# Joined multiplications, sums four pieces behind, and one transposed set of single weights

### What does this kernel compute?

```python
e = jnp.stack([tbl_0[ids[:, 0]], ..., tbl_31[ids[:, 31]]], axis=1)   # 512 x 32 x 64
p = inputs[:, ids_x, :]
q = inputs[:, ids_y, :]
pw = jnp.einsum('bpi,pij->bpj', p, w)
out = jnp.einsum('bpj,bpj->bp', pw, q)
...
h = jnp.concatenate([z, dense_ctx], axis=1)
h = jnp.maximum(h @ W_top1 + b_top1, 0.0)
h = jnp.maximum(h @ W_top2 + b_top2, 0.0)
y = h @ W_top3
```

### What was edited?

Sums are issued four pieces behind instead of one item behind (two entries), with a ring of 16 products instead of 12. Where the two banks of a piece are neighbours and it is no "left" item, one VectorE multiplication takes both, and `gathered` has its dimensions reordered for it. Both banks of a piece are waited for before its first matmul. The single weights of every second field are loaded apart, transposed on TensorE at the start and copied once, so that their product is taken with the roles of the two fields exchanged and the copy `e_moved` goes. The order model counts the last eight pieces as items instead of five, and the row sums of the second half are transposed ahead of the last item.

```diff
-PRODUCT_RING = 12
+PRODUCT_RING = 16
 ROW_RING = 12
 GATHER_RING = 16
 SUM_BATCH = 8
-SUM_LAG = 2
+
+SUM_LAG = 4
 REDUCE_LAG = 2
 
-LAST_ITEMS = 5
+LAST_ITEMS = 8
...
-                runs.append([pair(2 * m - 2 + 2 * odd, 2 * m - 1 + 2 * odd), 1, 0, 32 * (q + odd) + r + 1, odd])
-                empty.append((q + odd, r))
+                runs.append([pair(2 * m - 2 + 2 * odd, 2 * m - 1 + 2 * odd), 1, 0, 32 * (q + odd) + r + 1 - odd, odd])
+                empty.append((q + odd, r + odd))
...
-        freed.append(run("act", done, EVACUATE * (1 + taken % 2)))
+        freed.append(run("act", done, EVACUATE))
...
-        for _ in range(2):
+
+        if (len(freed) - SLOTS) % SLOTS == SLOTS - 1 or step[0] == "item" and ITEMS[step[2]][0] == "left":
             times.append(run("dve", done, PRODUCT))
-            freed.append(times[-1])
-
-    due = [0]
+            times.append(run("dve", done, PRODUCT))
+        else:
+            times += [run("dve", done, PRODUCTS)] * 2
+        freed.extend(times[-2:])
...
-        while 2 * items - SUM_LAG - summed >= SUM_BATCH:
+        done_items.append(items)
+        while 2 * done_items[max(0, placed - SUM_LAG)] - summed >= SUM_BATCH:
...
-    while len(who) < 2 * duos:
-        reduce_next()
-    steps += dense
-    steps += [("rows_z", 1)] + [("dense_1_rows", 1, n) for n in range(N1 // P)]
+        if len(who) == 2 * UNITS and not rows_z and items >= 2 * len(ITEMS) - 2:
+            steps += dense + [("rows_z", 1)]
+            rows_z = True
+    assert rows_z
+    steps += [("dense_1_rows", 1, n) for n in range(N1 // P)]
...
+    def both_at_once(s):
+
+        return slot_at[s, 0] % SLOTS < SLOTS - 1 and not (s[0] == "item" and ITEMS[s[2]][0] == "left")
...
-        gathered = sb("gathered", [P, GATHER_RING, TILES, 2, EMBED])
+        gathered = sb("gathered", [P, TILES, GATHER_RING, 2, EMBED])
...
-        e_moved = sb("e_moved", [P, 2, HALF])
...
+        single_raw = rows[:, 0:2, :, :, :].rearrange("p u t j l -> p (u t j l)").rearrange(
+            "p (g o k) -> p g o k", g=MS // 2, o=2)
...
-            act.wait_ge(singles_cleared, 1)
+            act.wait_ge(singles_cleared, 3)
             for m in range(MS):
                 i = 2 * m
-                act.dma_start(single_weights[64 * (m % 2):64 * (m % 2) + 64, m // 2, 1, :], w[pair(i, i + 1), :, :]
-                              ).then_inc(singles_loaded, 16)
+                to = single_raw if m % 2 else single_weights
+                act.dma_start(to[0:64, m // 2, 1, :], w[pair(i, i + 1), :, :]).then_inc(singles_loaded, 16)
...
+            act.wait_ge(slot_filled, 1)
+            nc.scalar.activation(single_weights[64:128, :, 0, :],
+                                 slots[64:128, 0, :].rearrange("p (g k) -> p g k", g=MS // 2), ACT.Copy
+                                 ).then_inc(singles_turned, 1)
...
-                    last = nc.scalar.activation(e_pairs[:, m, HALF * h:HALF * h + HALF], slot(s)[:, 0:HALF], ACT.Copy)
-                    if m % 2:
-                        x = MS * h + m
-                        if x >= 5:
-
-                            wait_filled(act, ("item", (x - 4) // MS, ITEMS.index(("left", (x - 4) % MS))), 1)
-                        last = nc.scalar.activation(e_moved[64:128, x // 2 % 2, :], slot(s)[0:64, 0:HALF], ACT.Copy)
-                    last.then_inc(fields_ready, 1)
+                    nc.scalar.activation(e_pairs[:, m, HALF * h:HALF * h + HALF], slot(s)[:, 0:HALF], ACT.Copy
+                                         ).then_inc(fields_ready, 1)
...
-                    fields = of[:, m:m + 1, :].broadcast_to((P, 2, HALF))
-                    for odd in range(2):
-                        e = entry(s, odd)
-                        if e >= PRODUCT_RING:
-                            dve.wait_ge(products_summed, e - PRODUCT_RING + 1)
-                        wait_filled(dve, s, odd)
-                        nc.vector.tensor_tensor(
-                            products[:, e % PRODUCT_RING, :].rearrange("p (c b) -> p c b", c=2),
-                            slot(s, odd).rearrange("p (c b) -> p c b", c=2),
-                            of[:, m - 1:m + 1, :] if what == "left" and not odd else fields, ALU.mult
-                        ).then_inc(products_ready, 1)
+                    e = entry(s, 0)
+                    if e >= PRODUCT_RING:
+                        dve.wait_ge(products_summed, e - PRODUCT_RING + 2)
+                    to = products[:, e % PRODUCT_RING:e % PRODUCT_RING + 2, :].rearrange(
+                        "p o (c b) -> p (o c) b", c=2)
+                    if both_at_once(s):
+                        wait_filled(dve, s, 1)
+                        nc.vector.tensor_tensor(to, both_slots(s).rearrange("p o (c b) -> p (o c) b", c=2),
+                                                of[:, m:m + 1, :].broadcast_to((P, 4, HALF)), ALU.mult
+                                                ).then_inc(products_ready, 1)
+                    else:
+                        for odd in range(2):
+                            wait_filled(dve, s, odd)
+                            nc.vector.tensor_tensor(
+                                to[:, 2 * odd:2 * odd + 2, :], slot(s, odd).rearrange("p (c b) -> p c b", c=2),
+                                of[:, m - 1:m + 1, :] if what == "left" and not odd else
+                                of[:, m:m + 1, :].broadcast_to((P, 2, HALF)), ALU.mult).then_inc(products_ready, 1)
...
-                    fields = gathered[:, 2 * g:2 * g + 2, :, :, :].rearrange("p s t f k -> p t s (f k)")
-                    for odd in range(2):
-                        u = unit(s, odd)
-                        if u >= ROW_RING:
-                            who = REDUCERS[u - ROW_RING]
-                            dve.wait_ge(rows_reduced[who], reduced_by(who, u - ROW_RING) + 1)
-                        wait_filled(dve, s, odd)
+                    fields = gathered[:, :, 2 * g:2 * g + 2, :, :].rearrange("p t s f k -> p t (s f k)")
+                    u = unit(s, 0)
+                    if u >= ROW_RING:
+                        for odd in range(2):
+                            who = REDUCERS[u + odd - ROW_RING]
+                            dve.wait_ge(rows_reduced[who], reduced_by(who, u + odd - ROW_RING) + 1)
+                    to = rows[:, u % ROW_RING:u % ROW_RING + 2, :, :, :].rearrange("p o t j l -> p o t (j l)")
+                    if both_at_once(s):
+                        wait_filled(dve, s, 1)
                         nc.vector.tensor_tensor(
-                            rows[:, u % ROW_RING, :, :, :].rearrange("p t (s f) k -> p t s (f k)", s=2),
-                            slot(s, odd).rearrange("p (t s k) -> p t s k", t=TILES, s=2), fields, ALU.mult
+                            to, both_slots(s).rearrange("p o (t k) -> p o t k", t=TILES),
+                            fields.unsqueeze(1).broadcast_to((P, 2, TILES, 4 * EMBED)), ALU.mult
                         ).then_inc(products_ready, 1)
+                    else:
+                        for odd in range(2):
+                            wait_filled(dve, s, odd)
+                            nc.vector.tensor_tensor(
+                                to[:, odd, :, :], slot(s, odd).rearrange("p (t k) -> p t k", t=TILES), fields, ALU.mult
+                            ).then_inc(products_ready, 1)
...
+            pe.wait_ge(singles_loaded, 16 * MS)
+            for g in range(MS // 2):
+                last = nc.tensor.transpose(slots[:, 0, EMBED * g:EMBED * g + EMBED],
+                                           single_raw[0:64, g, :, :].rearrange("k o l -> k (o l)"),
+                                           identity[0:64, 0:64])
+            last.then_inc(slot_filled, 1)
...
                     for odd in range(2):
                         free_slot(slot_at[s, odd])
+                    for odd in range(2):
                         block(s, odd, 0, pair_weights(4 * v + odd, 2 * m), of[64 * odd:64 * odd + 64, 2 * v, :])
...
-                    for odd, single in enumerate((of[0:64, :], e_moved[64:128, x // 2 % 2, :])):
+                    second = e_pairs[64:128, m, HALF * h:HALF * h + HALF]
+                    for odd, single in enumerate((of[0:64, :], second)):
...
+                    for odd in range(2):
+                        free_slot(slot_at[s, odd])
                     for t in range(TILES):
                         for odd in range(2):
                             i, half = 2 * a + odd, 64 * odd
-                            if t == 0:
-                                free_slot(slot_at[s, odd])
```

More of the change, by code:

```diff
@@ L41 @@
 PRODUCT = 0.6
+PRODUCTS = 1.14
 SUM = 0.215
@@ L156, in schedule @@
     now = {"pe": 0.0, "dve": 0.0, "act": 0.0, "pool": GATHERS_END}
-    freed, made, unit_made = [0.0] * SLOTS, [], []
+    freed, made, unit_made = [0.0] * (SLOTS + 1), [], []
     taken = items = duos = summed = cleared = placed = 0
-    turn = 0.0
+    turn, rows_z = 0.0, False
```

(45 more changed lines are left out.)

### Where does the old version spend its time?

The page is one execution under the profiler, slowest core; times in us unless marked ns, Lnnn a source line. Parts: engine busy times, 40 slices in busy tenths (PEclk is TensorE's granted clock), DMA queues, the critical chain, the costliest instruction groups (busy, mean ns, idle before and its releaser), DMA issues.

```text
span 248.9 us, 5448 instructions
## 1 busy us (share of the span) xinstructions
PE 211.9 (85%) x1496; PEld 141.9 (57%) x1496; DVE 183.8 (74%) x323; ACT 165.7 (67%) x1232; POOL 151.8 (61%) x217
## 2 busy tenths in 40 slices
PE   0118798699999989899998969999899999969886
PEld 0004454476575857557573836658586666834663
DVE  4004246499999999999999796859959699996410
ACT  0030111185989999899999691989939999991021
POOL 4777777777777777777777777713727634740000
PEclk9999999889999999999999999999999999997999
DMA  4999989983213211111111111100000000000000
GB/s 77 181 178 209 205 184 200 211 189 67 54 38 94 50 33 26 26 30 26 28 29 26 29 29 26 29 12 0 3 1 3 3 1 3 0 1 3 0 0 0
DMA packets 40922, 14.35 MB, mean 58 GB/s; under 512 B 37820, under 2 KB 38332, under 8 KB 40893
## 3 DMA queue, kind: packets, MB, share of 16 engines
q1 hardware_dynamic: 33916, 9.51, 20.8%
q0 software_dynamic: 4096, 4.20, 8.8%
q10 hardware_dynamic: 2880, 0.30, 1.1%
HBM read 14.00 MB, written 0.00 MB: 56 GB/s over the span
## 4 chain that ended last, share of the span: by engine, by line
PE 30%; DVE 29%; issue 21%; POOL 12%; ACT 4%; DMA 3%; DVEq 0%; ACTq 0%
DVE rows L565 14%; POOL gathered L435 12%; DVE products L549 10%; PE z_ps L704 7%; PE slots L676 7%; PE slots L625 6%; DVE row_sums L572 4%; PE slots L728 3%; PE slots L734 3%; ACT rows L491 2%; PE slots L743 2%; DMA gathered<-in_tbl,ids_sb 2%; DMA ids_sb<-in_ids 1%; PE slots L639 1%; PE slots L751 1%
## 5 line engine op out<-in xcount | busy, mean ns | idle before, releaser
L491 ACT ACTIVATE rows<-rows 128x64 f32<-128x64 f32 x584 | 139.7, 242 | 11.8 <-DVE rows L565 11.7
L435 POOL DMA_INDIRECT gathered<-in_tbl,ids_sb x128 | 121.0, 945 | 40.1 <-issue 36.6
L549 DVE TENSOR_TENSOR products<-slots,e_pairs 128x512 f32<-128x512 f32 x128 | 81.2, 680 | 39.9 <-PE slots L625 33.5
L491 ACT ACTIVATION_READ_ACCUMULATOR rows<-rows 128x1 f32 x584 | 110.0, 188 | 0.0
L565 DVE TENSOR_TENSOR rows<-slots,gathered 128x512 f32<-128x512 f32 x128 | 80.8, 680 | 9.0 <-PE slots L676 8.2
L625 PE MATMUL slots<-e_pairs,weights 64*128 64x256 f32 x448 | 75.8, 415 | 1.6 <-ACT e_moved L483 0.9
L676 PE MATMUL slots<-weights,e_pairs 64*128 64x256 f32 x512 | 73.7, 393 | 2.9 <-DVE rows L565 1.6
L676 PEld LDWEIGHTS slots<-weights,e_pairs 64*128 64x128 f32 x512 | 52.7, 189 | 16.4 <-issue 7.5
L625 PEld LDWEIGHTS slots<-e_pairs,weights 64*128 64x128 f32 x448 | 49.5, 197 | 17.4 <-issue 8.0
L450 POOL TENSOR_TENSOR rows<-rows 128x256 f32<-128x256 f32 (+4 forms) x70 | 27.7, 396 | 28.5 <-DVE rows L565 24.1
L704 PE MATMUL z_ps<-products,selector 128*32 128x512 f32 x256 | 31.7, 613 | 7.7 <-DVE products L549 7.6
(11 more groups left out here) (35 smaller groups left out, 64.7 us busy)
## 6 DMA issues: line engine op xcount, KB each, us to landing
weights<-in_L_rec_w SPq DMA_DIRECT2D x48, 128.0 KB
gathered<-in_tbl,ids_sb POOLq DMA_INDIRECT x128, 2.5
weights<-in_L_rec_w SPq DMA_DIRECT2D x10, 64.0 KB
weights<-in_L_rec_w SPq DMA_DIRECT2D x6, 96.0 KB
w_sb<-in_W_top SPq DMA_DIRECT2D x1, 512.0 KB
w_sb<-in_W_top SPq DMA_DIRECT2D x32, 2.0 KB
w_sb<-in_W_top SPq DMA_DIRECT2D x24, 4.0 KB
weights<-in_L_rec_w SPq DMA_DIRECT2D x10, 32.0 KB
```

The costliest lines, as they stand in the source:

```text
L435: pool.indirect_dma_start(out=gathered[:, x % GATHER_RING, t, f, :], out_offset=None, in_=tables[2 * m + f], in_offset=bass.IndirectOffset ...
L491: last = nc.scalar.activation(of, of, ACT.Copy, accum_out=row_sums_of(u)[:, t, k:k + 1])
L549: nc.vector.tensor_tensor(products[:, e % PRODUCT_RING, :].rearrange("p (c b) -> p c b", c=2), slot(s, odd).rearrange("p (c b) -> p c b", ...
```

### How fast was the old version?

| | |
|---|---|
| median of three | 251.03 us (249.53 to 251.05) |
| profiled execution | 250.69 us, span 248.9 us |
| TensorE (PE) busy | 211.9 us, 85% of the span |
| VectorE (DVE) busy | 183.8 us, 74% |
| ScalarE (ACT) busy | 165.7 us, 67% |
| GpSimd (POOL) busy | 151.8 us, 61% |
| mean granted TensorE clock | 0.986 of full speed |

### What happened to the run time?

Faster: a run takes 2.9% less time than it did.

The changed kernel takes 243.25 us (median of four, 242.75 to 244.02), the kernel before 250.28 us on the same chip. The ratio is 0.971, with a 95% interval of 0.967 to 0.9749: some 7 us less. The ratio is estimated from the single executions and is not the quotient of the two medians (0.9719); where the two ways of counting differ much, both are given. The profiled execution took 243.54 us, its span is 241.6 us.

A forecast was written before the change was run, and what follows sets the result against it. Gathers bound it to about 47 us, VectorE to about 150 us, then TensorE was fuller. Terms 2.5 + 1.5 + 2.5 + 1 = 7.5 us were taken as 6 us, giving 245.0 us, range 240.5 to 249.5.

The forecast's parts named there:

- the vanished copies: ScalarE: without second copies of 0.38 us it takes two or three row reductions from VectorE, worth 1.5 us.
- bound by TensorE's own work: From 150 us on TensorE is the fuller engine, busy 38.62 of 40 us.
- VectorE's joined multiplications: VectorE: 1.13 us each, 0.06 us less a piece; 5.8 us overall, about 2.5 us where VectorE bounds.
- Distant sums: TensorE: four pieces of distance and a ring of 16 remove nearly all 7.6 us of product waits; 2.5 us counted.
- The end: Kernel's end: the copy of the row sums, with TensorE idle 0.78 us, goes under the last items; 1 us.
- The start: Kernel's start: first transposes wait for all sixteen single weights and an extra copy; perhaps 1 us lost, swallowed by gathers.
- The feared other side: Seven banks: first bank back 0.6 us later, TensorE loses net 0.06 us on 128 pieces, 254 us; chance of slower 0.06.

### Why the predicted time was right and its reasons were only partly so

The prediction was 245.0 us, between 240.5 and 249.5, and the kernel takes 243.25 us. The time came out, in part by luck: the largest cause was not in the sum, one term of the sum did nothing, and others were off both ways.

**The main cause** of the 7 us is the part with the single weights, and in it that the field transposes are no longer held back. Before, every second field had to be copied to other partitions into one of two places, and the order model let TensorE transpose a field only when its copy had a place. In the order model of the kernel before the rule reads, with the place where it is asked:

```python
    def moved_free():

        x = taken - 4
        return x < 0 or x % 2 == 0 or items > len(ITEMS) * (x // MS) + ITEMS.index(("left", x % MS))
...
        if taken < HALVES * MS and now["pe"] >= landed(taken) and moved_free():
```

Now the second single weights are transposed once, no copy is needed, and the transposes are spread nearly evenly. With this part alone the old kernel took 246.57 us against 250.99 us, 5.0 us less by the ratio 0.9799 (4.4 us by the medians). That the order does it, and not the copies, is shown inside the changed kernel: with its instructions and the held order of steps the time was 255.36 us, 12.0 us more than with the free order (some 9.7 us at equal granted clock), although no field was copied, and with the copies as well it was 1.0 us more. For the kernel before it is argued from the trace: TensorE waited for a copy once, for 0.95 us ahead of the first piece at 18.51 us, where the gathers set the pace. The trace of the kernel before shows how a late field hurts. These are its field transposes, the last at 200.8 us, and those of the changed kernel, the last at 172.2 us, and then TensorE, VectorE and ScalarE of the kernel before around one field that came late:

```profile
L639 PEld LDWEIGHTS slots<-identity,gathered x64: 138/141/183, 7.4 to 200.8; 128*128 128x128 f32 x64
...
L680 PEld LDWEIGHTS slots<-identity,gathered x64: 137/141/230, 19.0 to 172.2; 128*128 128x128 f32 x64
...
179.82 1.13 PE L728 MATMUL slots<-z_sb,w_sb 128*128 128x256 f32 x4
180.78 1.03 PE L734 MATMUL slots<-z_sb,w_sb 128*128 128x256 f32 x4
181.65 0.60 PE L639 MATMUL slots<-identity,gathered 128*128 128x128 f32 x4
...
179.02 1.28 DVE L549 TENSOR_TENSOR products<-slots,e_pairs 128x512 f32<-128x512 f32 x2
183.44 1.29 DVE L549 TENSOR_TENSOR products<-slots,e_pairs 128x512 f32<-128x512 f32 x2 [3.14 <-ACT e_pairs L477]
...
182.28 0.38 ACT L477 ACTIVATE e_pairs<-slots 128x256 f32<-128x256 f32 x1
182.67 0.38 ACT L483 ACTIVATE e_moved<-slots 64x256 f32<-64x256 f32 x1
183.07 0.38 ACT L477 ACTIVATE e_pairs<-slots 128x256 f32<-128x256 f32 x1
```

Two fields are transposed together, behind a dense step that gives VectorE nothing; the copy of the first stands ahead of the second; and VectorE is idle for 3.14 us. Without such bunches VectorE was busy 35.64 instead of 30.82 us between 150 and 190 us, and ScalarE 37.35 instead of 30.02 us. That is not yet time won: up to 190 us the trace of the kernel before has 810 of 1024 pair matmuls (eight records a piece) and 192 of 256 sums, that of the changed kernel 824 and 192. That is about two pieces, some 2 us as an estimate from 1.1 us a piece. The rest of the 7.3 us between the spans lies behind 190 us, where the kernel before had more row work left (272 of ScalarE's instructions on it between 190 and 235 us against 207), and where TensorE waited 1.86 us for products and soon after ran for some 3 us at a granted clock of 0.50.

**The step that failed** is what I said of the vanished copies: that they return 16 times 0.38 us to ScalarE, which then takes two or three row reductions from VectorE, for 1.5 us. Nothing of this happened. In the changed kernel ScalarE's reductions stayed at 584 ACTIVATEs of 64 elements (73 banks, eight each), and VectorE does 45 reductions instead of 41; the model moved four from GpSimd to VectorE. With the single weights changed alone ScalarE did take two more banks, but VectorE had one more too, 42: all three came from GpSimd. I read the removed copies as removed busy time, and did not ask what the rule that went with them had held back. The code showed that rule and the busy rows by stretch showed the place: VectorE and ScalarE at three quarters between 150 and 190 us. I took that stretch as bound by TensorE's own work (38.62 of 40 us) and looked no further.

**VectorE's joined multiplications**: 1.13 us each was right, measured 1.13 to 1.14 us, and 95 were joined where I said 96. Their worth was put at 2.5 us; with them split again the kernel took 245.23 us, which is 1.3 us, not clear of the noise. The Trainium skill, page "Vector Engine (DVE) Microarchitecture Reference", section "Measured stream behaviour on trn2", gives 1.0417 ns per column and about 75 ns per instruction after overlap, measured on integer streams. By it, as an estimate, a joined one saves 0.075 us. This case's timelines agree in kind and show less, 0.05 to 0.06 us, and the measurement decides.

**Distant sums**: TensorE's wait of 7.6 us for products ahead of its sums did vanish. I counted 2.5 us for it, because some of it hid under VectorE's load. With the sums near again in an otherwise equal order the kernel took 247.12 us, so they are worth 3.4 us, clear of the noise. The step held; the size was somewhat low.

**The end**: that the copy of the row sums goes under the last items was put at 1 us. The wait of 0.78 us is gone, and with the old end it came back as named. That kernel took 244.88 us, 1.9 us more by the ratio and 1.0 us by the medians, with overlapping intervals; but its order and its reducers differ all along, so the size of this term is not shown.

**The start**: it lost more than the microsecond I gave it. The first piece starts at 20.64 us instead of 18.51 us, and as foreseen hardly any of it reaches the end: the chain that ended last still runs through the gathers, and the first piece behind them starts at 47.37 us, against 46.94 us before.

**The feared other side**, banks given back late: TensorE's waits for banks that VectorE frees did rise, from 3.3 to 8.9 us. They did not come from the joined multiplications, as the kernel with split ones has 9.2 us of them. Most of the rise need not be a loss: TensorE's busy time fell by 6.1 us at the same time (211.9 to 205.8 us), since the wait for a piece's second bank is no longer covered by the piece's first matmul (second matmuls started 9.2 us late in sum before, 0.1 us now). With the single weights changed alone, where both banks are not waited for first, busy time is still 210.5 us. What this part is worth in time, for better or worse, no run parted. The 254 us named for this case don't follow from its own terms either: 0.06 us on 128 pieces is 7.7 us, from 245 us 252.7 us.

The parts don't add up. The undone parts cost 1.3, 3.4, 1.9 and 13.0 us, together 19.6 us for a change worth 7 us. The order of steps ties them: with the old single weights the model, now free to delay sums, made an order with its last field at step 162 of 200 and a run of six duos near the end, and that kernel was slower (257.16 us) than the one before. The late last field can't be why it was slower than that, since the order of the kernel before has its last field at step 162 as well; that run of duos, and the rest of the order, are new. Nor are the 12 us what the old order cost the old kernel. In the trace of the changed kernel with the held order TensorE waits 3.5 us for fields that are just being copied to `e_pairs`, and 2.7 us for VectorE behind the six duos. How the 12 us divide between the late fields, that run and the clock stays open.

### What carries over to other kernels?

When a change removes a copy or a buffer, look for the ordering rule that the buffer imposed before counting the copy's busy time: 6 us of freed ScalarE took no reduction from VectorE, while this part, with its freed order, was worth 5.0 us by itself. In a kernel whose order is fixed ahead by a model, a gap of two engines at once in a stretch where the third looks full is a sign of the order, and the times of late producers (here the last transpose, 200.8 against 172.2 us) show it quickly. To measure one part of such a change keep the list of steps fixed, since a rescheduled kernel measures the schedule too.

### What did the runs show that I had not expected?

- TensorE at 38.62 of 40 us busy hid what an order cost. The better order gave only 14 matmuls more in that stretch (296 against 282); the time came back after 190 us, from the row work that VectorE and ScalarE had meanwhile done.
- A wait can hide in busy time: with both banks waited for ahead of a piece TensorE showed 6.1 us less busy time and 5.6 us more waits.
- All the other parts of a change that wins 7 us together lose 6 us when the one with the single weights is missing.
- Two VectorE multiplications of 512 elements that show 0.68 us each occupy the engine for 1.19 us together; the durations in a profile overstate what joining them saves by more than twice (0.14 us against 0.05 to 0.06 us).
